# Stacked high and low value columns in a split-precision attention kernel

### What is the reference?

```python
def attention(x, ctx, mask, wq, wk, wv, wo, bo):
    q = (x @ wq).reshape(b, n, H, DH).transpose(0, 2, 1, 3)
    k = (ctx @ wk).reshape(b, j, H, DH).transpose(0, 2, 1, 3)
    v = (ctx @ wv).reshape(b, j, H, DH).transpose(0, 2, 1, 3)
    sim = jnp.einsum('bhid,bhjd->bhij', q, k) * SCALE
    sim = jnp.where(mask[:, None, None, :], neg, sim)
    attn = jax.nn.softmax(sim, axis=-1)
    out = jnp.einsum('bhij,bhjd->bhid', attn, v)
    return out.transpose(0, 2, 1, 3).reshape(b, n, INNER) @ wo + bo
```

### What does the change do?

- The zero-padded value tiles become one tile in which each head's 64 high columns stand beside its 64 low columns. A matmul with the high probabilities and one with the low ones, for each head and key tile, then give all four partial products: rows 0 to 63 of the result come from the high values, rows 64 to 127 from the low ones, and the two heads lie side by side in one 128x512 bank.
- ScalarE copies rows 64 to 127 to SBUF (cross), VectorE adds them to rows 0 to 63 in one operation for each head (joined), one step later ScalarE writes the high part from the sum, and GpSimd, not VectorE, subtracts for the low part.
- The evacuation of the q and k projections (high part on ScalarE, low part on VectorE) moves from behind the exponentials and the reciprocal of the second head to a place ahead of them.
- The value evacuation is one operation for each part where it was two, and the zeroing of the padded tiles is gone.

```diff
@@ -218,7 +218,8 @@
              for n, k in enumerate(KINDS)}
         stage = at("stage", 64 * KB, [P, 4 * WCOLS])
         PT = at("probs_t_hi", 104 * KB, [P, 2, 2, ST, S], F32R), at("probs_t_lo", 112 * KB, [P, 2, 2, ST, S], F32R)
-        VP = at("vpad_hi", 120 * KB, [P, 2, ST, HG, P], F32R), at("vpad_lo", 128 * KB, [P, 2, ST, HG, P], F32R)
+        VS = at("v_stack", 120 * KB, [P, 2, ST, HG, 2, DH], F32R)
+        cross, joined = at("cross", 128 * KB, [DH, 2, S]), at("joined", 130 * KB, [P, 2, S])
         QK = at("qk_hi", 136 * KB, [P, 2, 2, S], F32R), at("qk_lo", 144 * KB, [P, 2, 2, S], F32R)
         OT = at("heads_t_hi", 140 * KB, [P, 4, S], F32R), at("heads_t_lo", 148 * KB, [P, 4, S], F32R)
         SM = at("scores", 152 * KB, [P, 2, ST, S])
@@ -568,6 +569,12 @@
             def both(ap):
                 return ap.unsqueeze(1).to_broadcast([P, ST, D])
 
+            def lo_of_pair(i):
+                pool.wait_ge(o_hi, i + 1)
+                wait(pool, out_done, i - 3)
+                pool.tensor_tensor(OT[1][:, i % 4, :], joined[:, i % 2, :], OT[0][:, i % 4, :].bitcast(F32),
+                                   ALU.subtract).then_inc(o_lo, 1)
+
             def norm_input(u):
                 pool.wait_ge(xstat_ready, u + 1)
                 norm_rows(0, rows[u % RING], rows[u % RING]).then_inc(qrow_ready, 1)
@@ -691,6 +698,8 @@
                 if i + 1 < NPAIR:
                     normalise(i + 1, 0)
                     normalise(i + 1, 1)
+                if i >= 2:
+                    lo_of_pair(i - 2)
                 split_late(i)
                 if p == 0:
                     residual(u)
@@ -702,6 +711,8 @@
                     norm_output(u - 1)
                 if p == 5 and u >= 1:
                     affine_output(u - 1)
+            lo_of_pair(NPAIR - 2)
+            lo_of_pair(NPAIR - 1)
             for i in range(NPAIR, NPAIR + 4):
                 split_late(i)
             bias_rows(0)
@@ -801,12 +812,14 @@
             def attend(i):
                 g, p = i // 2, i % PAIRS
                 pe.wait_ge(pj_lo, EVENT[("v", g)] + 1)
-                wait(pe, o_lo, i)
+                wait(pe, joined_ready, i)
                 for h in range(2):
                     pe.wait_ge(t_lo, 2 * i + h + 1)
                     for j in range(ST):
-                        last = product(pe, ps_pv[:, 0:S], tuple(v[:, g % 2, j, 2 * (i % 2) + h, :] for v in VP),
-                                       tuple(x[:, i % 2, h, j, :] for x in PT), h == 0 and j == 0, h == 1 and j == ST - 1)
+                        v = VS[:, g % 2, j, 2 * (i % 2) + h, :, :].rearrange("p s d -> p (s d)")
+                        for x in (PT[1], PT[0]):
+                            last = pe.matmul(ps_pv[:, h * S:(h + 1) * S], v, x[:, i % 2, h, j, :], start=h == 0 and j == 0 and x is PT[1],
+                                             stop=j == ST - 1 and x is PT[0], skip_group_check=True)
                 last.then_inc(pv_done, 1)
 
             def output(i):
@@ -986,12 +999,12 @@
                 else:
                     down(step, range(FC))
 
-        def vpad_half(vp, g, odd):
-
-            return vp[:, g % 2, :, odd:HG:2, DH * odd:DH * odd + DH]
-
-        def v_half(bank, odd):
-            return bank[:, :].rearrange("p (t h d) -> p t h d", t=ST, d=DH)[:, :, odd:HG:2, :]
+        def v_part(g, s):
+
+            return VS[:, g % 2, :, :, s, :].rearrange("p t h d -> p (t h) d")
+
+        def v_rows(bank):
+            return bank[:, :].rearrange("p (a d) -> p a d", d=DH)
 
         def flat(ap):
             return ap.rearrange("p a b -> p (a b)")
@@ -1009,11 +1022,8 @@
                 bank = ps_pj[m % 2]
                 act.wait_ge(pj_done, m + 1)
                 if kind == "v":
-                    if k == 0:
-                        act.wait_ge(pad_ready, 2)
                     wait(act, pv_done, 2 * (k - 1))
-                    for odd in range(2):
-                        last = act.activation(vpad_half(VP[0], k, odd), v_half(bank, odd), ACT.Copy)
+                    last = act.activation(v_part(k, 0), v_rows(bank), ACT.Copy)
                 elif kind == "qk":
                     wait(act, s_done, 2 * (k - 1))
                     last = act.activation(flat(QK[0][:, k % 2, :, :]), bank[:, :], ACT.Copy)
@@ -1034,10 +1044,14 @@
                 wait(act, pv_done, i - 1)
                 act.activation(flat(PT[0][:, i % 2, h, :, :]), ps_t[h][:, :], ACT.Copy).then_inc(t_hi, 1)
 
+            def cross_of_pair(i):
+                act.wait_ge(pv_done, i + 1)
+                act.activation(flat(cross[:, :, :]), ps_pv[DH:P, :], ACT.Copy).then_inc(cross_ready, 1)
+
             def hi_of_pair(i):
-                act.wait_ge(pv_done, i + 1)
+                act.wait_ge(joined_ready, i + 1)
                 wait(act, out_done, i - 3)
-                act.activation(OT[0][:, i % 4, :], ps_pv[:, 0:S], ACT.Copy).then_inc(o_hi, 1)
+                act.activation(OT[0][:, i % 4, :], joined[:, i % 2, :], ACT.Copy).then_inc(o_hi, 1)
 
             early(0)
             early(1)
@@ -1056,13 +1070,15 @@
                 if i + 1 < NPAIR:
                     exps(i + 1, 0)
                 hi_of_probs(i, 0)
+                if i + 2 < NPAIR:
+                    hi_of_bank(("qk", i + 2))
                 if i + 1 < NPAIR:
                     exps(i + 1, 1)
-                if i + 2 < NPAIR:
-                    hi_of_bank(("qk", i + 2))
                 hi_of_probs(i, 1)
+                if i >= 2:
+                    hi_of_pair(i - 2)
                 if i >= 1:
-                    hi_of_pair(i - 1)
+                    cross_of_pair(i - 1)
                 if i == 2 * PAIRS:
                     act.wait_ge(wg_in, 16)
                     act.activation(WG[0][:, :], flat(wg_raw[:, :, :]), ACT.Copy).then_inc(wg_split, 1)
@@ -1106,7 +1122,9 @@
                         act.wait_ge(raw_in[k], 16 * (load + 1))
                     act.activation(hi, src, ACT.Copy).then_inc(w_hi, 1)
 
+            hi_of_pair(NPAIR - 2)
             gelu_dense(0)
+            cross_of_pair(NPAIR - 1)
             hi_of_pair(NPAIR - 1)
             for step in range(STEPS):
                 e = HP * step
@@ -1192,9 +1210,7 @@
                 bank = ps_pj[m % 2]
                 dve.wait_ge(pj_hi, m + 1)
                 if kind == "v":
-                    for odd in range(2):
-                        last = dve.tensor_tensor(vpad_half(VP[1], k, odd), v_half(bank, odd),
-                                                 vpad_half(VP[0], k, odd).bitcast(F32), ALU.subtract)
+                    last = dve.tensor_tensor(v_part(k, 1), v_rows(bank), v_part(k, 0).bitcast(F32), ALU.subtract)
                 elif kind == "qk":
                     last = dve.tensor_tensor(flat(QK[1][:, k % 2, :, :]), bank[:, :], flat(QK[0][:, k % 2, :, :]).bitcast(F32),
                                              ALU.subtract)
@@ -1231,10 +1247,14 @@
                 dve.tensor_tensor(flat(PT[1][:, i % 2, h, :, :]), ps_t[h][:, :], flat(PT[0][:, i % 2, h, :, :]).bitcast(F32),
                                   ALU.subtract).then_inc(t_lo, 1)
 
-            def lo_of_pair(i):
-                dve.wait_ge(o_hi, i + 1)
-                dve.tensor_tensor(OT[1][:, i % 4, :], ps_pv[:, 0:S], OT[0][:, i % 4, :].bitcast(F32),
-                                  ALU.subtract).then_inc(o_lo, 1)
+            def join_pair(i):
+
+                dve.wait_ge(cross_ready, i + 1)
+                wait(dve, o_lo, i - 1)
+                for h in range(2):
+                    last = dve.tensor_tensor(joined[h * DH:(h + 1) * DH, i % 2, :], ps_pv[0:DH, h * S:(h + 1) * S], cross[:, h, :], ALU.add)
+                last.then_inc(joined_ready, 1)
+
 
             def residual_sum(u):
                 dve.wait_ge(out_done, PAIRS * (u + 1))
@@ -1362,8 +1382,6 @@
                 join()
 
             dve.memset(hin[:, :, :, :], 0.0).then_inc(zero_ready, 1)
-            for vp in VP:
-                dve.memset(vp[:, :, :, :, :].rearrange("p a b c d -> p (a b c d)").bitcast(F32), 0.0).then_inc(pad_ready, 1)
             input_stats(0)
             early(0)
             early(1)
@@ -1389,13 +1407,13 @@
                 if i + 1 < NPAIR:
                     invert_sums(i + 1, 0)
                 lo_of_probs(i, 0)
+                if i + 2 < NPAIR:
+                    lo_of_bank(("qk", i + 2))
                 if i + 1 < NPAIR:
                     invert_sums(i + 1, 1)
-                if i + 2 < NPAIR:
-                    lo_of_bank(("qk", i + 2))
                 lo_of_probs(i, 1)
                 if i >= 1:
-                    lo_of_pair(i - 1)
+                    join_pair(i - 1)
                 late_hi_pieces(i)
                 if i == 2 * PAIRS:
                     dve.wait_ge(wg_split, 1)
@@ -1406,8 +1424,8 @@
                     output_stats(u - 1)
                 if p == 1 and u + 1 < B:
                     input_stats(u + 1)
-            lo_of_pair(NPAIR - 1)
```

(7 more changed lines are left out.)

### What does the profiler show before the change?

The page is one execution under the profiler, slowest core; times in us unless marked ns, Lnnn a source line. Parts: engine busy times, 40 slices in busy tenths (PEclk is TensorE's granted clock), DMA queues, the critical chain, the costliest instruction groups (busy, mean ns, idle before and its releaser), DMA issues.

```text
span 1378.8 us, 32853 instructions
## 1 busy us (share of the span) xinstructions
PE 1345.2 (98%) x11598; PEld 1298.1 (94%) x11598; DVE 966.5 (70%) x2677; ACT 814.8 (59%) x2212; POOL 530.3 (38%) x913
## 2 busy tenths in 40 slices
PE   4999999999999999999999998999999999999999
PEld 3999999999998999999999998999999999999998
DVE  5777777777787777777777775544437777777754
ACT  3666766666666666666666664543236666566532
POOL 3644544534457434434434468776140000000040
PEclk9999999999999999999999999999999999999999
DMA  5060000000000004000000100110045666656621
GB/s 175 2 250 17 10 9 17 17 2 17 25 2 24 25 1 177 25 1 25 24 2 24 33 2 32 47 32 9 1 168 169 207 192 206 214 193 205 199 70 62
DMA packets 65185, 100.30 MB, mean 73 GB/s; under 512 B 4736, under 2 KB 53504, under 8 KB 65024
## 3 DMA queue, kind: packets, MB, share of 16 engines
q1 hardware_dynamic: 63488, 94.00, 20.8%
q0 software_dynamic: 1536, 4.20, 0.9%
HBM read 81.93 MB, written 16.25 MB: 71 GB/s over the span
## 4 chain that ended last, share of the span: by engine, by line
PE 90%; POOL 4%; DVE 2%; issue 2%; ACT 2%; DVEq 0%; ACTq 0%; POOLq 0%
PE ps_pj L47 10%; PE ps_pj L48 10%; PE ps_pj L49 10%; PE ps_t L797 9%; PE ps_s L787 8%; PE ps_pv L48 6%; PE ps_pv L49 6%; PE ps_pv L47 6%; PE ps_s L47 4%; PE ps_aux L47 4%; PE ps_aux L48 4%; PE ps_aux L49 4%; PE ps_s L49 4%; PE ps_s L48 4%; PE ps_t L830 1%
## 5 line engine op out<-in xcount | busy, mean ns | idle before, releaser
L555 POOL TENSOR_SCALAR probs<-probs,inv 128x256 f32<-128x256 f32 x512 | 240.5, 483 | 388.9 <-DVE inv L1227 388.6
L1028 ACT ACTIVATE probs<-scores,nb 128x256 f32<-128x256 f32 x512 | 255.0, 500 | 227.4 <-DVE nb L1217 214.5
L1217 DVE CUSTOM_DVE_ANT_0 scores<-ps_s,maskf 128x256 f32<-128x256 f32 x512 | 187.0, 421 | 65.3 <-PE ps_s L787 64.1
L1231 DVE TENSOR_TENSOR probs_t_lo<-ps_t,probs_t_hi 128x512 fp32r<-128x512 f32 x256 | 175.5, 686 | 13.4 <-ACT probs_t_hi L1035 2.1
L1089 ACT ACTIVATE gelu<-ps_pj 128x512 f32<-128x512 f32 x92 | 55.0, 598 | 188.9 <-PE ps_pj L49 188.9
L797 PE MATMUL ps_t<-ident,probs 128*128 128x128 f32 x1024 | 141.9, 281 | 11.4 <-POOL probs L555 11.4
L1277 DVE TENSOR_TENSOR ps_s<-ps_s,gelu 128x512 f32<-128x512 f32 x92 | 64.4, 699 | 126.3 <-PE ps_s L49 126.2
L1035 ACT ACTIVATE probs_t_hi<-ps_t 128x512 fp32r<-128x512 f32 x256 | 148.1, 579 | 2.8 <-PE ps_t L797 2.8
L47 PE MATMUL ps_pv<-probs_t_hi,vpad_lo 128*128 128x256 f32 x512 | 145.2, 284 | 0.0
L48 PE MATMUL ps_pv<-probs_t_lo,vpad_hi 128*128 128x256 f32 x512 | 145.0, 283 | 0.0
L49 PE MATMUL ps_pv<-probs_t_hi,vpad_hi 128*128 128x256 f32 x512 | 144.9, 283 | 0.0
(11 more groups left out here) (228 smaller groups left out, 4692.4 us busy)
## 6 DMA issues: line engine op xcount, KB each, us to landing
raw<-in_L_ffn_W SPq DMA_DIRECT2D x45, 1024.0 KB, 5.1
slot_rows<-hin SPq DMA_DIRECT2D x5, 768.0 KB, 8.1
xin<-slot_rows SPq DMA_DIRECT2D x15, 256.0 KB, 6.2
slot_out<-hin SPq DMA_DIRECT2D x15, 256.0 KB, 6.1
rows<-in_x SPq DMA_DIRECT2D x8, 256.0 KB, 2.8
after_self<-rows SPq DMA_DIRECT2D x8, 256.0 KB, 2.1
rows<-after_self SPq DMA_DIRECT2D x8, 256.0 KB, 2.8
cin<-in_ctx SPq DMA_DIRECT2D x8, 256.0 KB, 3.1
```

Of the source, the lines that this page charges most:

```text
L555: last = pool.tensor_scalar(PR[:, h, t, :], PR[:, h, t, :], inv[:, h, t:t + 1], 1.0, ALU.mult, ALU.mult)
L1028: last = act.activation(PR[:, h, t, :], SM[:, h, t, :], ACT.Exp, bias=nb[:, h, t:t + 1], scale=-1.0, accum_out=sums[:, h, t:t + 1])
L1217: last = dve.tensor_tensor_reduce(SM[:, h, t, :], ps_s[h][:, t * S:(t + 1) * S], maskf[:, i // PAIRS % 2, :], -SCALE, -LOWEST, ALU.add, AL ...
L1231: dve.tensor_tensor(flat(PT[1][:, i % 2, h, :, :]), ps_t[h][:, :], flat(PT[0][:, i % 2, h, :, :]).bitcast(F32), ALU.subtract).then_inc(t_l ...
```

### What were the times without the change?

| | before |
|---|---|
| time, median of 3 (lowest to highest) | 1383.15 us (1381.01 to 1383.37) |
| the profiled execution: time, span | 1380.62 us, 1378.8 us |
| TensorE busy | 1345.2 us, 98% of the span |
| VectorE busy | 966.5 us, 70% |
| ScalarE busy | 814.8 us, 59% |
| GpSimd busy | 530.3 us, 38% |
| mean granted TensorE clock | 0.996 |
| chain that ended last | TensorE 90%, GpSimd 4%, VectorE 2%, ScalarE 2%, issue 2% |

### Did it help?

Change in run time: +2.0%.

The changed kernel takes 1410.32 us (median of 8 runs, 1407.09 to 1412.41), the kernel before 1382.92 us beside it (1381.01 to 1383.43). The ratio is 1.020, 95% interval 1.0188 to 1.0211: slower by 27 us, where 53 us less had been forecast (1330 us). The profiled execution has a span of 1408.8 us, 30.0 us more.

A forecast was written before the change was run, and what follows sets the result against it. The prediction took TensorE to bound the kernel where the change acts: 1383 us, less 61 for removed matmuls, plus 8 for overruns in pairs with extra work, gave 1330 us, range 1319 to 1354.

The forecast's parts named there:

- TensorE bounds the kernel: Attention stage: TensorE busy 100.00 of 100 us, VectorE 75.17, ScalarE 67.38, GpSimd 41.58; a head pair takes 6.36 us.
- Four matmuls fewer a pair are 0.48 us, 61 us over the kernel, all of it on the path that sets the end: Product of probabilities and values: 8 matmuls for 12, 0.12 us each, over 128 pairs 61 us, all on TensorE.
- The added operations cost 0.58, 0.41 and 0.64 us, and all fit, VectorE at 88%: ScalarE copy, second VectorE operation, GpSimd half operation: VectorE then has 5.2 us, ScalarE 4.9, GpSimd 3.3 of 5.88.
- The loop through softmax fits, with about 0.3 us to spare: Plain pair, second head's normalisation to transposes: 1.2 us left, less 0.48 and 0.4 to 0.5, leaves about 0.3 us.
- The q and k evacuation placed ahead of the second exponentials takes 0.4 to 0.5 us of the slack: Softmax loop of a plain pair: the earlier evacuation uses 0.4 to 0.5 us of the 1.2 us left.
- Extra work costs 8 us more, 0.25 us at two places in a turn: Pairs with statistics, 1.29 us GpSimd operations or weight splits overrun: two overruns of 0.25 us in each of 16 turns.
- The way to slower: later exponentials and a fuller VectorE queue make softmax the limit: Every pair: softmax limits at over 6.36 us, say 6.45, and the kernel ends at 1395 us; chance of slower 0.04.
- the sum of 1330 us: Whole kernel: 1383 us less 61 for removed matmuls plus 8 for overruns by extra work gives 1330 us.

### Why was the prediction wrong?

The forecast was 1330 us, 53 us faster; the kernel became 27 us slower. The main cause: the new join of a pair (two VectorE additions) was put at the end of VectorE's step, behind ScalarE's last copy and ahead of the next maxima. It closed a ring: a circle of operations on VectorE and ScalarE, each of which waits for the one before it, from one set of maxima to the next. The ring takes 6.17 us a step, longer than the 5.75 us that TensorE then needs. With no instruction added or taken away, and the join only moved between the maxima of the two heads of the next step, the kernel took 1338.83 us instead of 1410.32.

- *TensorE bounds the kernel.* Right before the change, and only by 0.73 us a step: that is how long VectorE waited for the scores at the end of a plain step, one without extra work. After it, false: TensorE fell from 100.00 to 95.89 busy us in 100, and a plain step follows the ring.
- *Four matmuls fewer a pair are 0.48 us, 61 us over the kernel, all of it on the path that sets the end.* The size of 0.48 us was right: with the join moved, a plain step went from 6.23 to 5.75 us. That it lay on the path was wrong. With the four matmuls put back into the changed kernel the time was 1411.33 us, the same within 1 us; put back into the kernel with the join between the maxima, they cost 44.6 us. That is less than 61: the four turns in which weights are split (the first, the eighth, the ninth and the last) grew by 4.1 us together, where 31 steps of 0.48 are 14.9.
- *The added operations cost 0.58, 0.41 and 0.64 us, and all fit, VectorE at 88%.* The sizes were nearly right (0.59, 0.42 and 0.73), and the loads were not the limit: the kernel of 1338.83 us does the same work in less time, with VectorE busy 84 of 100 us. This is the step that failed. It added durations for each engine and asked whether the sum fits in a step. It did not ask what stands behind the new operation in its queue, nor what that operation waits for. The join waits for the copy of the lower rows, the last thing ScalarE does in a step, and the next maxima, which start everything on ScalarE, wait behind the join. In one step the scores were ready at 622.03 us, and their maxima began at 623.45, right behind the join. The Trainium skill's page "PSUM — Partial Sum Buffer", section "Engine vs sequencer instructions", calls the queues of ScalarE, VectorE and GpSimd strict FIFO, first in, first out. The trace agrees: the maxima waited those 1.4 us behind the join, though their input was there.
- *The loop through softmax fits, with about 0.3 us to spare.* The loop that was followed, through GpSimd's normalisation to the transposes, was not the one that closed first. The other has to be followed from maxima to maxima: 5.50 us before, 6.17 after.
- *The q and k evacuation placed ahead of the second exponentials takes 0.4 to 0.5 us of the slack.* It decided next to nothing: with that order alone put back the kernel took 1407.68 us, ratio 1.0182 (1.0165 to 1.0199) against 1.020 (1.0188 to 1.0211). The copy is on ScalarE's part of the ring in either place.
- *Extra work costs 8 us more, 0.25 us at two places in a turn.* Much too small on a closed ring: three steps of a turn of the first layer grew from 6.0 to 6.5 us to 6.8 to 7.4, since the residual sum (0.61 us) and the statistics stand between the join and the maxima. The turns that carry weight splits grew too, four of them by 14.9 us together, with the casts of the weights also standing between the join and the maxima. Such steps are where the kernel became slower than before and not just as fast: the plain steps alone gained 0.06 us each.
- *The way to slower: later exponentials and a fuller VectorE queue make softmax the limit.* It named the right engines with a chance of 0.04. Its reason, the later exponentials, was not it; the place of the join was. From first to last maxima the mean step is 842.2 / 127 = 6.63 us, where 6.45 was named.
- Left out of the sum: the zeroing of the padded value tiles, gone from the start. The first maxima came 2.9 us earlier.

A part of it took a second theory. With the join moved behind both maxima, the first ring was open, and yet the kernel took 1376.6 us, since the product with the values has one PSUM bank and had to wait until the join had emptied it: a second ring, of 6.15 us, from scores over both maxima, the join and the product to the next scores. Of the three places tried, only the one between the maxima is late enough for the first ring and early enough for the second.

Two things stay open. The 1338.83 us are 9 us above the sum of 1330 us. A plain turn of the second layer takes 47.3 us, where 50.8 - 8 x 0.48 = 46.9 was to be had. Most of the gap lies in the four turns with weight splits: in this kernel they are 3.0 us shorter together than in the kernel before, where 14.9 were to be had. Which operation holds TensorE up there was not followed. And a second bank for the product with the values, which would open the second ring in another way, was not tried.

### What carries over to other kernels?

When work moves off the busiest engine, don't only add up the others' loads: follow every operation that you add to what it waits for and to what stands behind it in its queue, until you are back at the same operation one step later. The longest such ring sets the step, here 6.17 us with no engine more than 82% busy beside a TensorE at 96%. An operation that ends one engine's step and waits for the end of another's ties the two together; put it one step later, and check the PSUM bank that it frees. And read how long the second engine waits at its step's end before the change (0.73 us here). What the change adds to the ring and what it takes off TensorE must together stay below that; here they were 0.67 + 0.48 = 1.15 us.

### What did the runs show of the hardware?

Half the partitions saved nothing: a VectorE addition of 64x256 took 418 ns in the changed kernel, a subtraction of 128x256 took 414 ns in the kernel before, both with one operand in PSUM.

The ScalarE copy of the heads, 128x256, took 376 ns out of PSUM (before) and 414 ns out of SBUF (after), 38 ns more. The Trainium skill's page "VectorE: DVE Perf Modes", section "The TRN2 errata — SBUF-src ops pay a fixed extra latency per instruction", gives ScalarE a fixed part of 224 cycles with a source in SBUF and 172 with one in PSUM, at 1.2 GHz. An estimate from that is 43 ns more, and the trace, with 38, is close to it.

With the low part of the heads on VectorE, its subtraction of 128x256 had both operands in SBUF. It took from 415 to 717 ns, half of the times 598 or more, where with one operand in PSUM the mean was 414. The shortest one shows that operands in SBUF alone do not cost more. In one step it ran from 643.39 to 643.99 us, and GpSimd's normalisation, in SBUF too, from 642.78 to 643.72. That GpSimd's operation held it up is a guess; no run separates the two.
